# Marks of non-zero signs: 48 of 128 made on VectorE instead of ScalarE

## The chip, the core and the metric

The kernel runs on one core of a Trainium2 chip. The core has a matrix engine (TensorE, PE in the profile), VectorE (DVE), ScalarE (ACT), GpSimd (POOL) and a queue of transfers (SP). They run at the same time and wait for each other by semaphores. The metric is the device time of one execution in microseconds: 1664.34 us in the median of 3 runs of the kernel before (1660.66 to 1664.87).

## The reference

One decoder layer over x of shape (4, 512, 256): 4 batches, 512 rows, width 256. After each of three parts the input is added and a layer norm taken.

- Self-attention with 16 heads of width 16. Of each head's q, k and v only the 2 largest magnitudes of 16 are kept. The scores are causal, and of each row only the 64 largest stay in the softmax:

```python
topk_vals, topk_idx = jax.lax.top_k(scores, k_keep)          # k_keep = 64
sparse_scores = _scatter_last(jnp.full_like(scores, neg_inf), topk_idx, topk_vals)
attn = jax.nn.softmax(sparse_scores, axis=-1)
```

- Cross-attention to 64 context rows.
- A layer of 8 experts with gates for the top two of each row, whose hidden part is `gelu(xin @ w1 + b1)`.

## The kernel before

A query tile is 128 rows of a batch, with 4 per batch (`qt` 0 to 3), 16 in all. Its scores have W = 128, 256, 384 or 512 columns. Heads are taken two at a time: a pair `p`, 8 per tile, is one slot of the program. `timeline` writes the same slots for every engine, and in each slot sorts that engine's pieces by a number that stands beside each piece (`(5.2, running)`). An engine works through its list in that order; nothing is reordered at run time.

A pair goes through five slots, each the work of one kind: scores in slot p, classify in p + 1, select in p + 2, keep in p + 3, out in p + 4. Those past slot 7 fall into the next tile. What this is about is keep. The threshold of a row (its 64th largest score) has been found by VectorE (`rounds`) and given its side by GpSimd (`threshold`). Then

- ScalarE's `compare` (line 796) writes `over`, the sign of threshold minus score: 1, 0 or -1, in bf16, once per head;
- ScalarE's `apart_of` (line 805) writes `apart`, twice the absolute value of `over`, for both heads in one instruction. It is 2 where the sign is not zero and 0 where the score equals the threshold: the mark;
- VectorE's `running` (line 1339) takes a running sum of mark minus 2 per head, called `count`, so that ties at the threshold can be numbered; `left` (1346) works out how many ties are wanted, and `kept` (1353) writes the mask `keep`;
- ScalarE's `exps` (825) takes the exponentials, and GpSimd's `mask` (566) multiplies them by `keep`. TensorE turns them (1010) and multiplies by the values (1026).

In ScalarE's list the pieces of a slot stand thus: scores copied out (0.2), compare (1, 1.1), mark (1.15), exps (1.2, 1.3), in tiles 2 and 3 the second head's scores (1.9), turned probabilities copied out, copies for the later layers (4.05), signs and counts of the next pair (5.3), and last, in some slots, `gelus` (6, line 868). A gelu and an exponential need different tables, hence a table load of 1.28 us before each group.

The later layers of a tile run beside the attention of the two tiles behind it. `segment` spreads them over 13 steps: heads_o turned and multiplied by w_o in step 1, the norm's result x_all (1439) turned to x_t and multiplied to queries in step 2, the second attention's scores at the end of step 2 (line 1055), their softmax in step 3 (`m`, line 1497), and the experts with the gelus in steps 7 to 10, which fall into slots 2 to 5 of the second tile behind. The scores of step 2 and the experts' hidden parts share one bank (`psC`), so line 1055 waits for the last gelu of the tile before. In the first two tiles of batch 0 there is no such tile yet, and so no gelus.

GpSimd also gates the experts' inputs and hidden parts (616, 625). While a batch runs, VectorE, GpSimd and TensorE prepare the projections of the next (`sparse_next`, lines 1258 to 1271).

Of the kernel before, what the change touches and what calls it, by code (L numbers as in the profile page):

```python
# [20 lines left out]
QT = T // P  # L21
# [11 lines left out]
SLOTS = NH // 2  # L33
VW = HD + 1
SEARCHED = (0, 3)
# [12 lines left out]
class Linear:  # L48
# [11 lines left out]
        return Linear(self.reg, self.times * n, self.plus * n)  # L60

    __radd__, __rmul__ = __add__, __mul__


def half_of(b):
# [4 lines left out]
def val(n):  # L70

    if not isinstance(n, Linear):
        return n
    scaled = n.reg * n.times if n.times != 1 else n.reg
    return scaled + n.plus if n.plus else scaled


def wait(eng, sem, value):

    if isinstance(value, Linear) or value > 0:  # L80
        eng.wait_ge(sem, val(value))


def build(nc, a):
    nc.disable_value_cache = True
    with ExitStack() as ctx:
        def sb(name, shape, dt=F32):
            return ctx.enter_context(nc.sbuf_tensor(name, shape, dt))

        def sem(name):  # L90
            return ctx.enter_context(nc.semaphore(name))
# [50 lines left out]
        apart = sb("apart", [P, 2, 2, T], BF16)  # L142
        twos = sb("twos", [P, T], BF16)
        mark = [mark_all[:, k, :] for k in range(2)]
        over_all = sb("over", [P, 4, T], BF16)
# [28 lines left out]
        wanted = sb("wanted", [P, 2])  # L174
# [129 lines left out]
        counted = sem("counted")  # L304
# [7 lines left out]
        tallied = sem("tallied")  # L312
# [4 lines left out]
        over_ready = sem("over_ready")  # L317
        apart_ready = sem("apart_ready")
        keep_ready = sem("keep_ready")
# [173 lines left out]
        def _(pool):  # L493
# [81 lines left out]
            def flag(b, qt, p):  # L575

                s, r, v = 8 * (QT * b + qt) + p, p % 4, nc.gpsimd
                two = (P, 2, 8)
                pool.wait_ge(side_made, val(s + 1))
                if qt in SEARCHED:  # L580
                    pool.wait_ge(counted, val(4 * s + 4))
                else:
                    pool.wait_ge(tallied, val(2 * SLOTS * b + (SLOTS * (qt - 1) + p + 1)))
                v.tensor_tensor(ranks[:, r, :], side[:, r, :], positive[:, r, :], ALU.add).then_inc(flag_made, 1)
                pool.wait_ge(flag_made, val(s + 1))
                pool.sem_inc(pool_carried, 1)
                v.tensor_reduce(far[0:1, r:r + 1], ranks[:, r, :], mybir.AxisListType.XYZWC, ALU.max).then_inc(flag_ready, 1)
                wait(pool, found_ready, s - 1)
                v.tensor_tensor(dist_of[:, p % 2, :, :], iota8[:, :].unsqueeze(1).to_broadcast(two),
                                ranks[:, r, :].unsqueeze(2).to_broadcast(two), ALU.subtract).then_inc(flag_ready, 1)  # L590
# [42 lines left out]
            def attention(kind, b, qt, p):  # L633
                if kind == "scores":
                    ahead = [(qt, 0)] if qt == 0 and p == 0 else []
                    if p < SLOTS - 1:
                        ahead.append((qt, p + 1))
                    elif qt < QT - 1:
                        ahead.append((qt + 1, 0))
                    return [(0, lambda: [heads_of(b, *q) for q in ahead])]  # L640
                if kind == "classify":
                    return [(4, lambda: flag(b, qt, p))]
                if kind == "select":
                    return [(5.2, lambda: threshold(b, qt, p))]
                if kind == "keep":
                    return [(22, lambda: mask(b, qt, p, 0)), (22.1, lambda: mask(b, qt, p, 1))]
                return []
# [30 lines left out]
        def _(act):  # L678
# [82 lines left out]
            def counts(b, qt, p):  # L761


                W, s = (qt + 1) * P, 8 * (QT * b + qt) + p
                r = p % 4
                act.wait_ge(s_ready, val(2 * s + 2))
                wait(act, flag_made, s - 3)
                wait(act, sided_ready, 2 * (s - 1))
                for k in range(2):
                    nc.scalar.activation(signs[(2 * p + k) % 8][:, 0:W], S[(2 * p + k) % 8][:, 0:W], ACT.Sign, scale=-1.0,  # L770
                                         accum_out=balance[:, r, k:k + 1]).then_inc(counted, 1)
                if qt in SEARCHED:
                  for k in range(2):
                    act.wait_ge(counted, val(4 * s + k + 1))
                    nc.scalar.activation(no_signs[k][:, 0:W], signs[(2 * p + k) % 8][:, 0:W], ACT.Relu, scale=-1.0,
                                         accum_out=positive[:, r, k:k + 1]).then_inc(counted, 1)
                else:
                    act.wait_ge(counted, val(4 * s + 2))
                    act.sem_inc(counted, 2)
                wait(act, thresh_ready, s - 3)  # L780
                nc.scalar.activation(turn_to[:, r, :], balance[:, r, :], ACT.Sign, bias=lean[:, qt:qt + 1]).then_inc(turn_made, 1)
                nc.scalar.activation(side[:, r, :], balance[:, r, :], ACT.Relu, bias=reach[:, qt:qt + 1]).then_inc(side_made, 1)
# [17 lines left out]
            def apart_of(b, qt, p):  # L800

                W, s, h = (qt + 1) * P, 8 * (QT * b + qt) + p, 2 * p % 4
                act.wait_ge(over_ready, val(2 * s + 2))
                wait(act, keep_ready, 2 * (s - 1))
                nc.scalar.activation(apart[:, p % 2, :, 0:W], over_all[:, h:h + 2, 0:W], ACT.Abs, scale=2.0).then_inc(apart_ready, 1)  # L805
# [388 lines left out]
        def _(dve):  # L1194
# [105 lines left out]
            def then(ins):  # L1300

                ins.then_inc(step, 1)
                at[0] += 1
                return at[0]

            def after(number):

                dve.wait_ge(step, number)

            def classify(b, qt, p):  # L1310

                W, s, r, v, n = (qt + 1) * P, 8 * (QT * b + qt) + p, p % 4, nc.vector, {}

                def largest():
                    dve.wait_ge(s_ready, val(2 * s + 2))
                    wait(dve, exp_done, 2 * (s - 4) + 2)
                    then(v.tensor_reduce(neg_m[:, r, :], S_all[:, 2 * p % 8:2 * p % 8 + 2, 0:W], X, ALU.max, negate=True))  # L1317

                def tally():
                    dve.wait_ge(counted, val(4 * s + 2))  # L1320
                    wait(dve, flag_made, s - 3)
                    for k in range(2):
                        tallies = v.tensor_scalar(mark_c[k][:, 0:W], signs[(2 * p + k) % 8][:, 0:W], 0.0, 0.0,
                                                  ALU.is_lt, ALU.add, accum_out=positive[:, r, k:k + 1])
                    tallies.then_inc(tallied, 1)

                return [(2.1, tally), (2.2, largest)] if qt not in SEARCHED else [(2.2, largest)]

            def keep_first(b, qt, p):

                W, s, r, v, n = (qt + 1) * P, 8 * (QT * b + qt) + p, p % 4, nc.vector, {}
                o = [over[(2 * p + k) % 4] for k in range(2)]

                def running():
                    dve.wait_ge(twos_made, 1)
                    dve.wait_ge(apart_ready, val(s + 1))
                    wait(dve, keep_ready, 2 * s)
                    for k in range(2):
                        n[k] = then(v.tensor_tensor_scan(count[:, k, 0:W], apart[:, p % 2, k, 0:W], twos[:, 0:W],  # L1339
                                                         4.0 * KEEP - 2.0 * W, ALU.add, ALU.subtract))  # L1340

                def left():


                    after(n[1])
                    n["wanted"] = then(v.scalar_tensor_tensor(out=wanted[:, :], in0=count[:, :, W - 1], scalar=0.5,  # L1346
                                                              in1=balance1[:, r, :], op0=ALU.mult, op1=ALU.subtract))

                def kept():
                    after(n["wanted"])  # L1350
                    for k in range(2):
                        wait(dve, prob_ready, 2 * s + k - 1)
                        v.scalar_tensor_tensor(out=keep[k][:, 0:W], in0=count[:, k, 0:W], scalar=wanted[:, k:k + 1],  # L1353
                                               in1=o[k][:, 0:W], op0=ALU.is_ge, op1=ALU.is_gt).then_inc(keep_ready, 1)

                return [(5.2, running), (5.3, left), (5.5, kept)]
# [153 lines left out]
            def attention(kind, b, qt, p):  # L1510
                work = {"classify": classify, "select": select, "keep": keep_first}
                return work[kind](b, qt, p) if kind in work else []
# [126 lines left out]
```

## Time and profile before

| | |
|---|---|
| median of 3 runs | 1664.34 us |
| profiled execution | 1667.88 us, span 1666.1 us |
| busy VectorE, ScalarE | 81%, 70% of the span |
| busy TensorE, GpSimd | 74%, 55% |
| TensorE's granted clock, mean | 0.783 of full speed |

Busy time leaves out waits, branches and the issue of transfers. An engine's share is a mean over stretches of very different kinds, so the table by stretch and the waits tell more than the shares do. A timeline row has the start in us, the duration in us, the engine, the line and the operation, with the count of instructions merged in it; brackets give the idle time ahead of it and what ended it.

### The profile page before, as it was taken

The page shows a single profiled execution, that of the slowest core. Times are in us where ns is not written, and L with a number is a line of the kernel's source. Part 1 is how long each engine was busy: PE and PEld are TensorE (multiplying, and loading weights), DVE is VectorE, ACT ScalarE, POOL GpSimd, SP SyncE. Part 2 cuts the span into 40 slices and gives each one's busy share as a digit, 9 for nine tenths or more (in the row PEclk, how much of TensorE's full clock was granted, in tenths as well). Part 3 has the DMA queues.
Part 4 walks back from the last instruction along what each step waited for, and adds up shares of the span by engine and source line. Part 5 has one row for each costly group of instructions (what it writes and reads, how often), then busy time and mean ns, then how long its engine had stood idle before and what let it go on. Part 6 is the DMA issues. An engine that isn't in the chain of part 4 may idle for free. (4 is left out here: it accounts for less than half of the span.)

```text
span 1666.1 us, 25174 instructions
## 1 busy us (share of the span) xinstructions
PE 1234.8 (74%) x5963; PEld 946.3 (57%) x5963; DVE 1353.2 (81%) x3197; ACT 1166.5 (70%) x3186; POOL 915.9 (55%) x1492
## 2 busy tenths in 40 slices
PE   5357797786878787875677879677586778777587
PEld 3245575564756566564565647456465657556464
DVE  6689979988777999888868899999877586989711
ACT  1287787885878687785587877687597887886321
POOL 4547675543747685643546766563464665443323
PEclk8556697887878789696688879788597889897578
DMA  7000000000000000000000000000000000000000
GB/s 221 1 4 5 17 1 18 3 1 26 2 24 1 23 1 8 13 1 13 13 8 17 8 17 7 13 1 7 13 1 20 7 14 7 14 1 4 13 4 16
DMA packets 21853, 24.58 MB, mean 15 GB/s; under 512 B 3881, under 2 KB 19266, under 8 KB 21698
## 3 DMA queue, kind: packets, MB, share of 16 engines
q1 hardware_dynamic: 18128, 20.66, 4.0%
q10 hardware_dynamic: 3570, 2.24, 0.5%
q8 instruction: 49, 0.80, 0.2%
q14 instruction: 106, 0.87, 0.2%
HBM read 20.73 MB, written 2.17 MB: 14 GB/s over the span
## 5 line engine op out<-in xcount | busy, mean ns | idle before, releaser
L566 POOL TENSOR_TENSOR prob<-prob,keep 128x128 f32<-128x128 f32 (+3 forms) x256 | 251.7, 1002 | 165.0 <-DVE keep L1353 164.7
L999 PE MATMUL psSF<-k_t,q_h 128*128 128x256 f32 (+3 forms) x512 | 252.6, 598 | 97.9 <-ACT S_all L759 51.2
L598 POOL TENSOR_TENSOR thresh<-fetched,turn_to 128x2 f32<-128x2 f32 x96 | 68.3, 712 | 317.7 <-DVE fetched L1420 317.5
L1339 DVE TENSOR_TENSOR_SCAN count<-apart,twos 128x128 f32<-128x128 bf16 (+3 forms) x256 | 216.7, 888 | 18.0 <-ACT apart L805 12.8
L1010 PE MATMUL psPU<-ident,prob 128*128 128x128 f32 x640 | 132.2, 325 | 115.0 <-ACT prob_t L840 67.8
L1018 PE MATMUL psPU<-w_o,w_q 128*128 128x240 f32 x512 | 161.1, 466 | 53.3 <-DVE keep L1353 53.3
L796 ACT ACTIVATE over<-S_all,thresh 128x128 bf16<-128x128 f32 (+3 forms) x256 | 142.1, 564 | 83.3 <-POOL thresh L598 69.7
L1026 PEld LDWEIGHTS psO<-v_s,prob_t 128*128 128x128 f32 x1280 | 184.8, 220 | 11.8 <-issue 8.0
L1010 PEld LDWEIGHTS psPU<-ident,prob 128*128 128x128 f32 x640 | 90.1, 168 | 156.9 <-issue 82.4
L1026 PE MATMUL psO<-v_s,prob_t 128*128 128x17 f32 x1280 | 177.5, 277 | 0.1
L999 PEld LDWEIGHTS psSF<-k_t,q_h 128*128 128x128 f32 x512 | 103.1, 249 | 127.1 <-issue 65.1
L1018 PEld LDWEIGHTS psPU<-w_o,w_q 128*128 128x128 f32 x512 | 117.9, 246 | 93.3 <-issue 82.5
L1374 DVE MAX8 eight<-count 128x8 f32<-128x512 f32 (+2 forms) x332 | 156.7, 513 | 9.8
L1087 PE MATMUL psC<-x_in,w 128*128 128x128 f32 x960 | 149.8, 322 | 10.1 <-POOL x_in L616 10.1
L1087 PEld LDWEIGHTS psC<-x_in,w 128*128 128x128 f32 x960 | 144.5, 236 | 22.5 <-issue 20.7
L557 POOL TENSOR_TENSOR q_h<-q_t,head_rows 128x128 f32<-128x128 f32 x256 | 143.0, 579 | 1.5 <-ACT k_t L696 1.4
L840 ACT ACTIVATE prob_t<-psPU 128x384 f32<-128x384 f32 (+1 forms) x128 | 69.3, 541 | 101.5 <-PE psPU L1010 101.1
L1353 DVE SCALAR_TENSOR_TENSOR keep<-count,wanted,over 128x128 bf16<-128x128 f32 (+3 forms) x256 | 132.0, 557 | 4.8 <-DVE wanted L1346 0.3
L825 ACT ACTIVATE prob<-S_all,neg_m 128x128 f32<-128x128 f32 (+3 forms) x256 | 128.8, 550 | 0.7
L1099 PE MATMUL psSF<-w,hid_all 128*128 128x256 f32 x480 | 118.1, 390 | 0.0
L770 ACT ACTIVATE signs<-S_all 128x128 bf16<-128x128 f32 (+3 forms) x256 | 116.8, 461 | 0.1
L1317 DVE TENSOR_REDUCE neg_m<-S_all 128x2 f32<-128x256 f32 (+3 forms) x128 | 104.1, 813 | 9.9 <-ACT S_all L755 9.4
(205 smaller groups left out, 2963.9 us busy)
## 6 DMA issues: line engine op xcount, KB each, us to landing
gate_b<-gate_rows SPq DMA_DIRECT2D x16, 512.0 KB, 3.7
w<-in_w SPq DMA_DIRECT2D x2, 2048.0 KB
x_rows<-in_x SPq DMA_DIRECT2D x16, 128.0 KB, 2.2
out<-fin SPq DMA_DIRECT2D x16, 128.0 KB
x_n<-in_x_t SPq DMA_DIRECT2D x12, 128.0 KB, 3.7
w_qkv<-in_w_qkv SPq DMA_DIRECT2D x1, 768.0 KB, 5.9
prob_t<-in_x_t SPq DMA_DIRECT2D x4, 128.0 KB, 3.2
gate_b<-in_ctx_t ACTq DMA_DIRECT2D x4, 128.0 KB
```

The lines of the kernel that those rows point to most:

```text
L557: nc.gpsimd.tensor_tensor(q_h[h % 4][:, :], q_t[:, h // 8, ds(qtile(half_of(b), qt), P)], head_rows[:, h % 8, :], ALU.mult).then_inc(qh_re ...
L566: nc.gpsimd.tensor_tensor(E, E, keep[k][:, 0:W], ALU.mult).then_inc(prob_ready, 1)
L796: nc.scalar.activation(over[h % 4][:, 0:W], S[h % 8][:, 0:W], ACT.Sign, scale=-1.0, bias=thresh[:, p % 4, k:k + 1], accum_out=balance1[:, ...
L825: nc.scalar.activation(prob[h % 4][:, 0:W], S[h % 8][:, 0:W], ACT.Exp, bias=neg_m[:, p % 4, k:k + 1]).then_inc(exp_done, 1)
L999: nc.tensor.matmul(out, q_h[h % 4][:, :], k_t[:, h // 8, ds(half_of(b) * T, W)], start=True, stop=False)
L1010: mm = nc.tensor.transpose(psP[:, col + j * P:col + (j + 1) * P], prob[h % 4][:, j * P:(j + 1) * P], ident[:, :])
L1018: nc.tensor.matmul(psP[:, 0:WARM], w_q2[:, 0, 0:P], w_o[:, 0, 0:WARM], start=True, stop=True)
L1026: mm = nc.tensor.matmul(psO[:, h * VW:(h + 1) * VW], prob_t[k][:, j, :], v_s[:, ds(QT * half_of(b) + j, 1), h, :].rearrange("p t v -> p (t ...
L1087: mm = nc.tensor.matmul(up_ps(f, e)[:, g * P:(g + 1) * P], w_1[:, e, c, g * P:(g + 1) * P], x_in(f, e)[:, c, :], start=(c == 0), stop=(c = ...
L1339: n[k] = then(v.tensor_tensor_scan(count[:, k, 0:W], apart[:, p % 2, k, 0:W], twos[:, 0:W], 4.0 * KEEP - 2.0 * W, ALU.add, ALU.subtract))
L1353: v.scalar_tensor_tensor(out=keep[k][:, 0:W], in0=count[:, k, 0:W], scalar=wanted[:, k:k + 1], in1=o[k][:, 0:W], op0=ALU.is_ge, op1=ALU.is ...
L1374: v.max(eight[:, k, :], y[k][:, 0:W]).then_inc(picked, 1)
```

## The change

48 of the 128 pairs get their marks from VectorE: those whose keep falls into slots 2 to 5, unless the tile whose scores are made there is the fourth. Slot 2 holds pair 7 of the tile before, slots 3 to 5 hold pairs 0 to 2. VectorE writes the same values (2 where `over` is not 0) into the same buffer, and waits for `over_ready` in place of `apart_ready`. The marks' semaphore is now counted only over ScalarE's share, by `so_far`. The tests of who counts the signs (`scalar_counts`) say what `qt in SEARCHED` said, so nothing moves by them.

```diff
+GELU_SLOTS = range(2, 6)
+def scalar_marks(qt, p):
+
+    return (SLOTS * qt + p + 3) // SLOTS % QT == QT - 1 or (p + 3) % SLOTS not in GELU_SLOTS
+def so_far(test, wanted, b, qt, p):
+
+    return sum(test(q // SLOTS % QT, q % SLOTS) is wanted for q in range(SLOTS * (QT * b + qt) + p + 1))
...
             def apart_of(b, qt, p):
 
                 W, s, h = (qt + 1) * P, 8 * (QT * b + qt) + p, 2 * p % 4
+                if not scalar_marks(qt, p):
+                    return
                 act.wait_ge(over_ready, val(2 * s + 2))
...
                 def running():
                     dve.wait_ge(twos_made, 1)
-                    dve.wait_ge(apart_ready, val(s + 1))
+                    if scalar_marks(qt, p):
+                        dve.wait_ge(apart_ready, so_far(scalar_marks, True, b, qt, p))
+                    else:
+                        h = 2 * p % 4
+                        dve.wait_ge(over_ready, 2 * s + 2)
+                        wait(dve, keep_ready, 2 * (s - 1))
+                        after(then(v.tensor_scalar(apart[:, p % 2, :, 0:W], over_all[:, h:h + 2, 0:W], 0.0, 2.0,
+                                                   ALU.not_equal, ALU.mult)))
                     wait(dve, keep_ready, 2 * s)
```

The order of instructions on ScalarE in batch 1, slot 4 of the second tile, from the last gelu to the copy of the turned heads, before:

```order
L868 ACTIVATE hid_all<-psC,b 128x128
L755 ACTIVATE S_all<-psSF 128x2x256 [waits exp_done,s_made]
L796 ACTIVATE over,balance<-S_all,thresh 128x256 [waits keep_ready,thresh_ready] x2
L805 ACTIVATE apart<-over 128x2x256 [waits keep_ready,over_ready]
L825 ACT_TABLE_LOAD [waits prob_turned]
L825 ACTIVATE prob<-S_all,neg_m 128x256 [waits over_ready]
L825 ACTIVATE prob<-S_all,neg_m 128x256 [waits prob_turned,over_ready]
L836 ACTIVATE prob_t<-psPU 128x2x256 [waits pv_done,prob_turned]
L846 ACTIVATE heads_t<-psB 128x256 [waits g1_turn]
```

The same place on ScalarE in the changed kernel, whose lines are numbered some 18 to 20 higher:

```order
L888 ACTIVATE hid_all<-psC,b 128x128
L773 ACTIVATE S_all<-psSF 128x2x256 [waits exp_done,s_made]
L814 ACTIVATE over,balance<-S_all,thresh 128x256 [waits keep_ready,thresh_ready] x2
L845 ACT_TABLE_LOAD [waits prob_turned]
L845 ACTIVATE prob<-S_all,neg_m 128x256 [waits over_ready]
L845 ACTIVATE prob<-S_all,neg_m 128x256 [waits prob_turned,over_ready]
L856 ACTIVATE prob_t<-psPU 128x2x256 [waits pv_done,prob_turned]
L866 ACTIVATE heads_t<-psB 128x256 [waits g1_turn]
```

The mark is gone and all behind it has moved up by one place. On VectorE the same slot reads, before (the running sum is a SCALAR_TENSOR_TENSOR here and a TENSOR_TENSOR_SCAN in the trace):

```order
L1420 TENSOR_REDUCE fetched<-found 128x2 [waits thresh_ready]
L1339 SCALAR_TENSOR_TENSOR count<-apart,twos 128x256 [waits keep_ready,apart_ready,twos_made]
L1339 SCALAR_TENSOR_TENSOR count<-apart,twos 128x256
L1346 SCALAR_TENSOR_TENSOR wanted<-count,balance 128x2 [waits step]
L1353 SCALAR_TENSOR_TENSOR keep<-count,wanted,over 128x256 [waits prob_ready,step]
```

and in the changed kernel, same slot of VectorE:

```order
L1447 TENSOR_REDUCE fetched<-found 128x2 [waits thresh_ready]
L1362 TENSOR_SCALAR apart<-over 128x2x256 [waits keep_ready,over_ready,twos_made]
L1366 SCALAR_TENSOR_TENSOR count<-apart,twos 128x256 [waits keep_ready,step]
L1366 SCALAR_TENSOR_TENSOR count<-apart,twos 128x256
L1373 SCALAR_TENSOR_TENSOR wanted<-count,balance 128x2 [waits step]
L1380 SCALAR_TENSOR_TENSOR keep<-count,wanted,over 128x256 [waits prob_ready,step]
```

VectorE has one instruction more, between the search's result and the running sum, and the sum waits for it (`step`).

## Rows read from the trace of the kernel before

**Rows 1.** The page: busy us of each engine, share of the span, instructions.
```profile
PE 1234.8 (74%) x5963; PEld 946.3 (57%) x5963; DVE 1353.2 (81%) x3197; ACT 1166.5 (70%) x3186; POOL 915.9 (55%) x1492
```

**Rows 2.** Stretches: length, busy PE, PEld, DVE, ACT, POOL; PEclk, DMA share, GB/s.
```profile
83.00:124.00 41.00, 24.63 (x86) 17.15 (x86) 35.72 (x155) 34.45 (x147) 19.23 (x60) 0.56 0.01 4
424.00:466.00 42.00, 35.45 (x213) 30.86 (x212) 29.64 (x96) 37.44 (x120) 26.15 (x53) 0.89 0.00 1
496.00:540.00 44.00, 38.15 (x193) 30.80 (x193) 34.56 (x67) 36.72 (x97) 33.61 (x55) 0.82 0.01 2
577.00:628.00 51.00, 44.59 (x227) 35.85 (x228) 46.92 (x83) 41.27 (x97) 39.95 (x55) 0.84 0.00 1
1347.00:1394.00 47.00, 38.24 (x218) 30.45 (x217) 34.85 (x75) 40.56 (x98) 32.19 (x56) 0.95 0.01 2
```

**Rows 3.** VectorE's waits: us in total, times, longest us.
```profile
DVE m L1497 <- PE psC L1055: 47.4, 11, 9.2
DVE count L1339 <- ACT apart L805: 12.8, 7, 3.1
```

**Rows 4.** ScalarE's marks by shape: count | busy us, mean ns | idle before us.
```profile
L805 ACT ACTIVATE apart<-over 128x256 bf16<-128x256 bf16 x32 | 13.3, 416 | 1.0
L805 ACT ACTIVATE apart<-over 128x512 bf16<-128x512 bf16 x32 | 20.2, 630 | 1.0
L805 ACT ACTIVATE apart<-over 128x768 bf16<-128x768 bf16 x32 | 27.0, 843 | 1.0
L805 ACT ACTIVATE apart<-over 128x1024 bf16<-128x1024 bf16 x32 | 33.8, 1057 | 1.0
```

**Rows 5.** VectorE's nearest operations: ns min/median/max by line; the tally by shape, as above.
```profile
L1387 DVE TENSOR_SCALAR dist<-dist x94: 157/165/1585, 80.6 to 1563.6; 128x16 f32<-128x16 f32 x94
...
L1403 DVE TENSOR_SCALAR mark<-signs,shut,low x16: 366/376/779, 268.2 to 1414.6; 128x384 bf16<-128x384 bf16 x16
...
L1323 DVE TENSOR_SCALAR_CACHE_REDUCE mark_c<-signs 128x256 bf16<-128x256 bf16 x64 | 24.1, 412 | 2.2 <-ACTq L779 2.2
L1323 DVE TENSOR_SCALAR_CACHE_REDUCE mark_c<-signs 128x384 bf16<-128x384 bf16 x64 | 32.6, 546 | 5.4 <-ACTq L779 5.4
```

**Rows 6.** Timeline, 88 to 93 us: start us, us, engine, line, operation, xcount.
```profile
88.16 0.42 ACT L805 ACTIVATE apart<-over 128x256 bf16<-128x256 bf16 x1
...
92.17 0.74 DVE L1339 TENSOR_TENSOR_SCAN count<-apart,twos 128x128 f32<-128x128 bf16 x2
92.94 0.16 DVE L1346 SCALAR_TENSOR_TENSOR wanted<-count,balance 128x2 f32<-128x2 f32 x1
```

**Rows 7.** Timeline, 421 to 423 us, VectorE and GpSimd.
```profile
421.55 1.58 DVE L1387 TENSOR_SCALAR dist<-dist 128x16 f32<-128x16 f32 x1
...
421.70 1.40 POOL L616 TENSOR_TENSOR x_in<-x_t,gate_b 128x256 f32<-128x256 f32 x2
```

**Rows 8.** Timeline, 515 to 538 us, batch 1, tile 1 stretch.
```profile
515.87 0.37 ACT L846 ACTIVATE heads_t<-psB 128x256 f32<-128x256 f32 x1
...
516.29 2.08 PE L1040 MATMUL psB<-w_o,heads_t 128*128 128x256 f32 x4 [1.72 <-ACT heads_t L846]
...
525.17 1.81 DVE L1339 TENSOR_TENSOR_SCAN count<-apart,twos 128x256 f32<-128x256 bf16 x2 [3.12 <-ACT apart L805]
...
537.27 1.23 DVE L1497 TENSOR_REDUCE m<-psC 128x16 f32<-128x1024 f32 x1 [3.56 <-PE psC L1055]
```

**Rows 9.** Timeline, 447 to 462 us, batch 1, tile 0 stretch.
```profile
447.72 0.80 DVE L1439 TENSOR_SCALAR x_all<-res,mv,rstd 128x256 f32<-128x256 f32 x1
...
448.58 0.44 PE L1034 MATMUL psB<-ident,x_all 128*128 128x128 f32 x2 [0.49 <-DVE x_all L1439]
...
450.48 0.37 ACT L846 ACTIVATE x_t<-psB 128x256 f32<-128x256 f32 x1
...
450.90 2.08 PE L1047 MATMUL psB<-x_t,w_q 128*128 128x128 f32 x8 [1.88 <-ACT x_t L846]
...
460.69 1.22 DVE L1497 TENSOR_REDUCE m<-psC 128x16 f32<-128x1024 f32 x1 [5.37 <-PE psC L1055]
```

More of the change, by code:

```diff
@@ L62, with scalar_counts @@
     __radd__, __rmul__ = __add__, __mul__
+GELU_SLOTS = range(2, 6)
+def scalar_counts(qt, p):
+    return qt in SEARCHED
+def scalar_marks(qt, p):
+    return (SLOTS * qt + p + 3) // SLOTS % QT == QT - 1 or (p + 3) % SLOTS not in GELU_SLOTS
+def so_far(test, wanted, b, qt, p):
+    return sum(test(q // SLOTS % QT, q % SLOTS) is wanted for q in range(SLOTS * (QT * b + qt) + p + 1))
 def half_of(b):
@@ L579, in flag @@
                 pool.wait_ge(side_made, val(s + 1))
-                if qt in SEARCHED:
-                    pool.wait_ge(counted, val(4 * s + 4))
+                if scalar_counts(qt, p):
+                    pool.wait_ge(counted, 4 * s + 4)
                 else:
-                    pool.wait_ge(tallied, val(2 * SLOTS * b + (SLOTS * (qt - 1) + p + 1)))
+                    pool.wait_ge(tallied, so_far(scalar_counts, False, b, qt, p))
                 v.tensor_tensor(ranks[:, r, :], side[:, r, :], positive[:, r, :], ALU.add).then_inc(flag_made, 1)
@@ L771, in counts @@
                                          accum_out=balance[:, r, k:k + 1]).then_inc(counted, 1)
-                if qt in SEARCHED:
+                if scalar_counts(qt, p):
                   for k in range(2):
@@ L1325, in tally @@
                     tallies.then_inc(tallied, 1)
-                return [(2.1, tally), (2.2, largest)] if qt not in SEARCHED else [(2.2, largest)]
+                return [(2.2, largest)] if scalar_counts(qt, p) else [(2.1, tally), (2.2, largest)]
             def keep_first(b, qt, p):
```

## The prediction

> **What bounds the kernel now.** I read the page's busy shares first: VectorE 1353.2 us of a span of 1666.1, ScalarE 1166.5 [rows 1]. VectorE is the fullest engine and gets more work, ScalarE less, so by averages the change loses. It has to be read where it acts. The change touches three stretches per batch: slots 2 to 5 while query tile 0, 1 or 2 has its scores made. I call them the tile 0, tile 1 and tile 2 stretch.
>
> The table by stretch came next [rows 2]. In the tile 0 stretch of batch 0 (83 to 124, no gelus yet) VectorE is busy 35.72 of 41 us, in the tile 2 stretch of batch 1 (577 to 628) 46.92 of 51, ScalarE 41.27. In the tile 0 and tile 1 stretches of batch 1 it is the other way: VectorE 29.64 of 42 and 34.56 of 44, ScalarE 37.44 and 36.72. The tile 2 stretch of batch 3 (1347 to 1394) has 34.85 and 40.56 of 47. So there are two kinds of stretch, and the same mark costs in one and pays in the other.
>
> The waits say what ends there [rows 3]. VectorE waits 47.4 us, 11 times, for the second attention's scores (m, from TensorE), and 12.8 us, 7 times, for the marks themselves. The first is a wait for ScalarE at one remove: those scores go into the bank that the gelus read, and TensorE may not start them before the last gelu.
>
> **What is moved.** 48 of the 128 marks: by the order, 16 of 2x128 elements, 16 of 2x256, 12 of 2x384 and 4 of 2x512. On ScalarE one takes 416, 630, 843 or 1057 ns [rows 4]. Sum: 6.7 + 10.1 + 10.1 + 4.2 = 31.1 us less busy time, a ninth of it (3 + 4 marks, 3.6 us) in batch 0 before the first gelu, where nothing waits for ScalarE.
>
> **What a mark costs on VectorE.** No row shows it. It is an operation with one bf16 source, a bf16 result and two constants. Below, the nearest rows are the addition of 8 to 16 distances, 165 ns in the median, and the one-source bf16 operation that gives the sides in the search, 376 ns in the median for 384 elements with two scalars read from memory [rows 5]. Between them lie 211 ns for 368 elements, part of it for the scalars. Above, there is the tally of signs, one bf16 source with a sum: 412 ns for 256 and 546 for 384 elements, 1.05 ns for each further element [rows 5]. Low end: 165 ns plus a quarter of that pace, as the 384-element row allows (165 + 0.26 x 384 = 265, the rest for its two scalars): 230, 300, 365 and 430 ns. High end at the tally's pace: 412, 680, 950 and 1220. I take the low end, being nearest to the row that is the same kind of instruction. Each mark adds one hand-over within VectorE, since the count waits for it: some 0.04 us, as between a count's end (92.17 + 0.74 = 92.91) and the start at 92.94 of what waits for it [rows 6]. So 0.27, 0.34, 0.41 and 0.47 us; in sum 4.3 + 5.4 + 4.9 + 1.9 = 16.5 us more on VectorE, 7.2 + 11.5 + 11.9 + 5.0 = 35.6 at the high end.
>
> The Trainium skill (VectorE: DVE Perf Modes, on the TRN2 errata) gives 58 cycles plus a quarter of the elements for such an operation, so 127 to 327 ns; the sum would be an estimated 11.5 instead of 16.5 us. No run here shows that form.
>
> **Where the mark costs.** In stretches that VectorE bounds it comes on top whole. In batch 0, tile 0, the mark was ready at 88.16 + 0.42 = 88.58 and its count started only at 92.17 [rows 6]: what ScalarE saves there nobody waits for. Costs: batch 0 tile 0: 3 x 0.27 = 0.8; batch 0 tile 1: 0.27 + 3 x 0.34 = 1.3; tile 2 of batches 1 and 2: 0.34 + 3 x 0.41 = 1.6 each, of which I take back 0.7 once, since scores copied out sooner start the next expert sooner there. That is 4.6 us. Also, VectorE and GpSimd hold each other up: a 16-element operation that takes 165 ns took 1.58 us when two products of GpSimd, 1.40 us together, ran beside it [rows 7]. The scan that now follows meets the same holds, so most of this only moves from the count to the mark. I add 0.1 us for each of the 15 marks in these stretches: 1.5. Costs: 6.1 us.
>
> The Trainium skill (SBUF — State Buffer, on the two separate sides) says that the loser of that port blocks for the other's whole instruction, and that only VectorE's two-port modes and two-source operations take it. That speaks against the change, for the mark would be a taker; rows 7 agree with it. By it each mark is one more try for the port, and the extra GpSimd slot between mark and count is not free: an estimated 3 us in place of my 1.5.
>
> **Where it pays.** Tile 1 of batches 1 to 3. In batch 1, VectorE stands 3.12 us idle until a mark ends, ahead of its count at 525.17, and 3.56 us before m at 537.27 [rows 8]. Before both, ScalarE works without a pause except on TensorE, and TensorE in turn stood 1.72 us until ScalarE's copy of 515.87 (heads_t) [rows 8]; behind that copy TensorE goes through w_o to the next expert, for whose result the gelus wait. So a mark taken from ScalarE ahead of the copy brings the whole ring forward. What goes is 0.63 us and as much of a hand-over as on VectorE, 0.04; three marks lie in the ring, 2.0 us per stretch, 6.0 in all. VectorE's own added 0.34 stands where it waited. The fourth mark, in slot 2, goes for nothing: there the gelus wait for TensorE, whose work hangs on VectorE.
>
> Tile 0 of batches 1 to 3. The wait for m at 460.69 is 5.37 us [rows 9], but what leads to it from 450.90 is TensorE without a pause, starting from ScalarE's copy of x_t at 450.48. ScalarE could start that 3 x 0.44 = 1.3 us sooner. Its input, though, comes from VectorE: x_all ends at 448.52, its transposes at 449.02, about 449.1 with the hand-over, and VectorE now carries 0.47 + 0.27 = 0.74 more before it. New start 449.85 in place of 450.48: 0.6 us, 1.8 in all.
>
> Tile 2 of batches 0 and 3 (ScalarE 40.56 of 47 us [rows 2]): a mark takes 0.84 + 0.04 from ScalarE, and behind it there stands the copy of the second head's scores, for which TensorE waits before the next expert. I let two of three marks through, since here VectorE's searches bound a slot or two: 1.75 each, 3.5 in all. The other mark of note, in the last slot 2 (after 1566), I cost at nothing: VectorE's 0.47 there against an exp that comes 1 us sooner.
>
> **Sum.** 6.1 - 6.0 - 1.8 - 3.5 = -5.2 us. The profiled execution took 1667.88 us around its span of 1666.1, so 1662.7 on its scale; the median of the runs is 1664.34, 3.5 below, so 1659.1. What is late next in a tile 1 stretch is TensorE's ring itself, and VectorE once its waits of some 8 us are used up.
>
> **Rivals.**
> Nothing comes of it. For it: ScalarE itself waits for TensorE in these stretches, and TensorE's granted clock was 0.82 to 0.95 of full speed there [rows 2], a mix of its levels of 1.2 and 2.4 GHz, so that what ScalarE gives back may be waited away; against it: TensorE's 1.72 us for heads_t. If half of the gains pass and the port takes 3 instead of 1.5 us: 7.6 - 5.7 = +1.9, with all gains but tile 0's and tile 2's +1.6; I put it at 1666, between -2 and +4 us.
>
> More comes of it. For it: waits of 3 to 5 us before m in one stretch after another, and 31.1 us taken from the engine that leads to them. If tile 0 passes 1.3 + 1.06 us and tile 2 all three marks (2.6), the gains are 6.0 + 7.1 + 5.2 = 18.3, less 6.1: 12.2. Half of what this adds over the forecast's 5.2 gives -8.7 us: 1656.
>
> Slower: the mark runs at the tally's pace. Place: the same 15 marks in VectorE's stretches. They cost 3 x 0.45 + (0.45 + 3 x 0.72) + 2 x (0.72 + 3 x 0.99) = 11.3 us and 1.5 for the port. Tile 0's x_all comes 1.26 + 0.45 = 1.7 us later, past its 1.4 us of room, so +0.3 three times; tile 2 of batches 0 and 3 keeps 1 us each, tile 1 its 2.0. Sum 11.3 + 1.5 + 0.9 - 2 - 6 = +5.7: 1670. It decides once a mark of 2x256 takes over 0.65 us. Against it stand the 376 ns for 384 elements.
>
> That the marks don't move is excluded: the order shows all 48.
>
> **How the numbers follow.** Forecast 45%, nothing 26%, more 17%, slower 12%. What a measurement of this kernel tells from no change is 0.3%, 5.0 us. The forecast lies at that bound: 26 points beyond it, 19 within. Nothing: 3 faster, 22 within, 1 slower. More: 17 faster. Slower: 11, and 1 within. So 0.46, 0.42 and 0.12. Range 1652 to 1668: down to where most of "more" is held, up to where the high-end mark is only half felt.
>
> **What would show it.** A mark on VectorE of 0.23, 0.30, 0.37 and 0.43 us in the median, stretched ones beside GpSimd products. The wait for apart gone from tile 1 and a shorter one for over in its place; m's wait shorter by some 2 us in tile 1, under 1 in tile 0. The tile 0 stretch of batch 0 longer by 0.8 us. Marks of over 0.65 us for 2x256 would make it wrong, and so would a tile 1 stretch that does not shorten: then the ring runs through TensorE and not through ScalarE.

## The result, and the profile after

The changed kernel takes 1655.02 us in the median of 11 runs (1649.34 to 1657.92), the kernel before 1664.02 in 11 runs beside it. The ratio is 0.9948, with a 95% interval of 0.9933 to 0.9964: faster by 0.5%, some 8.7 us. The forecast was 1659.1 in a range of 1652 to 1668; its gain was 5.2 us.

The page of the changed kernel, busy us by engine, answering to [rows 1]:

```profile
PE 1217.8 (74%) x5963; PEld 934.1 (57%) x5963; DVE 1368.8 (83%) x3245; ACT 1138.0 (69%) x3138; POOL 910.3 (55%) x1492
```

48 instructions went from ScalarE to VectorE. ScalarE is busy 28.5 us less, VectorE 15.6 more. The fullest engine became fuller and the kernel faster.

VectorE's waits of the changed kernel (us in total, times, longest), answering to [rows 3]:

```profile
DVE m L1524 <- PE psC L1075: 37.5, 11, 8.7
DVE den L1472 <- PE psO L1046: 25.6, 8, 11.4
DVE apart L1362 <- ACT over L814: 6.9, 4, 3.1
DVE apart L1362 <- issue: 2.2, 2, 1.9
```

The 12.8 us for marks are gone and 6.9 us for what the mark is made of (over) stand in their place. The wait for m fell from 47.4 to 37.5 us here and to 38.8 in a second trace of the changed kernel. It is not a sure sign of ScalarE's relief: with the change but for batch 0's first seven marks it is 44.8 and 42.7 us, though that kernel is no slower.

The marks on VectorE and the counts behind them in the changed kernel, by shape (busy us, mean ns, idle time ahead):

```profile
L1366 DVE TENSOR_TENSOR_SCAN count<-apart,twos 128x256 f32<-128x256 bf16 x64 | 46.7, 770 | 0.5
L1366 DVE TENSOR_TENSOR_SCAN count<-apart,twos 128x128 f32<-128x128 bf16 x64 | 23.7, 412 | 0.6
...
L1362 DVE TENSOR_SCALAR apart<-over 128x512 bf16<-128x512 bf16 x16 | 14.3, 894 | 8.4 <-ACT over L814 6.1 <-issue 2.2
...
L1362 DVE TENSOR_SCALAR apart<-over 128x768 bf16<-128x768 bf16 x12 | 5.9, 488 | 0.8 <-ACT over L814 0.8
...
L1362 DVE TENSOR_SCALAR apart<-over 128x256 bf16<-128x256 bf16 x16 | 5.6, 348 | 0.0
```

The same counts in the kernel before:

```profile
L1339 DVE TENSOR_TENSOR_SCAN count<-apart,twos 128x256 f32<-128x256 bf16 x64 | 51.9, 851 | 15.5 <-ACT apart L805 12.7 <-issue 2.9
L1339 DVE TENSOR_TENSOR_SCAN count<-apart,twos 128x128 f32<-128x128 bf16 x64 | 27.2, 467 | 0.0
```

The means of the marks (348, 894, 488 ns) lie above the forecast's, but the counts behind them got shorter by 3.5 and 5.2 us. In some places the hold by GpSimd moved from the count to the mark; in others, shown below, it came on top.

One traced execution must not be taken for the difference. The two that are shown lie 18.5 us apart, twice what the medians say. From the last count on, where the two kernels have the same work left, they read (length, busy PE, PEld, DVE, ACT, POOL, PEclk, DMA share, GB/s), before and then after:

```profile
1570.00:1666.00 96.00, 76.26 (x371) 59.24 (x370) 21.14 (x52) 21.26 (x54) 32.97 (x47) 0.75 0.03 9
```

```profile
1562.00:1647.00 85.00, 66.26 (x369) 51.46 (x368) 20.68 (x53) 20.50 (x52) 32.14 (x46) 0.84 0.03 10
```

The same work took 96 us at a granted clock of 0.75 and 85 us at 0.84. Some 0.8 of these 11 us lie in the last count and keep themselves. The other 10 lie behind them, where the granted clock was 0.77 and 0.86, and so 10 of the 18.5 us go with TensorE's clock and not with the marks. VectorE's longest wait there shows it: before, in the changed kernel, and in a second trace of the changed kernel:

```profile
1594.94 0.26 DVE L1445 RECIPROCAL den<-psO 128x16 f32<-128x16 f32 x1 [18.74 <-PE psO L1026]
```

```profile
1579.16 0.26 DVE L1472 RECIPROCAL den<-psO 128x16 f32<-128x16 f32 x1 [11.43 <-PE psO L1046]
```

```profile
1586.23 0.26 DVE L1472 RECIPROCAL den<-psO 128x16 f32<-128x16 f32 x1 [17.41 <-PE psO L1046]
```

The changed kernel has it both ways. What sets the clock of this end in a given run is not shown. So what follows compares medians of runs and, for stretches, groups of traces.

### The profile page after: what moved, and what is told of

Read it like the earlier page. It is cut to its first block and busy times, and to the rows that moved or that the text cites. A ratio compares the mean times of both kernels' runs of the same rounds, so it can differ in the third digit from the quotient of the medians.

```text
span 1647.5 us, 25175 instructions
## 1 busy us (share of the span) xinstructions
PE 1217.8 (74%) x5963; PEld 934.1 (57%) x5963; DVE 1368.8 (83%) x3245; ACT 1138.0 (69%) x3138; POOL 910.3 (55%) x1492
## 5 line engine op out<-in xcount | busy, mean ns | idle before, releaser
L1019 PE MATMUL psSF<-k_t,q_h 128*128 128x256 f32 (+3 forms) x512 | 248.2, 589 | 94.9 <-ACT S_all L777 51.6
L1366 DVE TENSOR_TENSOR_SCAN count<-apart,twos 128x128 f32<-128x128 bf16 (+3 forms) x256 | 208.2, 855 | 1.7
L1046 PEld LDWEIGHTS psO<-v_s,prob_t 128*128 128x128 f32 x1280 | 181.7, 217 | 12.8 <-issue 9.9
L1046 PE MATMUL psO<-v_s,prob_t 128*128 128x17 f32 x1280 | 174.2, 274 | 0.0
L1019 PEld LDWEIGHTS psSF<-k_t,q_h 128*128 128x128 f32 x512 | 101.4, 245 | 123.9 <-issue 64.4
L1107 PEld LDWEIGHTS psC<-x_in,w 128*128 128x128 f32 x960 | 141.1, 232 | 24.3 <-issue 23.0
```

What stands on the lines that cost most here:

```text
L1019: nc.tensor.matmul(out, q_h[h % 4][:, :], k_t[:, h // 8, ds(half_of(b) * T, W)], start=True, stop=False)
L1046: mm = nc.tensor.matmul(psO[:, h * VW:(h + 1) * VW], prob_t[k][:, j, :], v_s[:, ds(QT * half_of(b) + j, 1), h, :].rearrange("p t v -> p (t ...
L1107: mm = nc.tensor.matmul(up_ps(f, e)[:, g * P:(g + 1) * P], w_1[:, e, c, g * P:(g + 1) * P], x_in(f, e)[:, c, :], start=(c == 0), stop=(c = ...
```

## Experiments

All ratios are to the kernel before in runs on the same chip, with 95% intervals. First the two halves of the change.

**Relief alone.** ScalarE no longer makes the 48 marks, VectorE makes none either: its count reads the signs themselves, so those counts are not the real ones.

```diff
-                        after(then(v.tensor_scalar(apart[:, p % 2, :, 0:W], over_all[:, h:h + 2, 0:W], 0.0, 2.0,
-                                                   ALU.not_equal, ALU.mult)))
+                        of = apart[:, p % 2, k, 0:W] if scalar_marks(qt, p) else over_all[:, 2 * p % 4 + k, 0:W]
```

> Left out: the 48 moved marks are made by nobody; VectorE's running sums of those pairs read the signs themselves, so the mask differs from the reference. This is ScalarE's relief without VectorE's cost. Theory A (the ring through ScalarE and TensorE ends the tile 1 and tile 0 stretches; a mark on VectorE costs only where VectorE bounds): 12 to 18 us faster than before, and the difference to the changed kernel (9 us faster) is small, 4 to 8 us. Theory B (VectorE bounds nearly everywhere, so its added busy time counts whole, some 20 us): about 25 us faster. Theory C (the gain is chance of TensorE's clock or of the run): within 5 us of the changed kernel's time, with no order between the two.

Measured: 1654.01 us, 0.9936 [0.9911, 0.9961]: 10.6 us faster, where 12 to 18 were expected.

**Cost alone.** ScalarE makes all 128 marks as before, and VectorE makes the 48 over again.

```diff
-                if not scalar_marks(qt, p):
-                    return
...
-                        dve.wait_ge(over_ready, 2 * s + 2)
-                        wait(dve, keep_ready, 2 * (s - 1))
+                        dve.wait_ge(apart_ready, s + 1)
```

> ScalarE makes all 128 marks as before, and VectorE writes the 48 again with the same values: VectorE's cost without ScalarE's relief. Theory A: 4 to 10 us slower than before, most of it in the tile 0 and 1 stretches of batch 0 and tile 2 of batches 1 and 2, next to nothing in tile 1 of batches 1 to 3 except where the mark now follows ScalarE's late one. Theory B: 15 to 20 us slower. Theory C: unchanged within 3 us.

Here VectorE's mark also waits for ScalarE's, which it does not do in the changed kernel. Measured: 1665.84 us, 1.0023 [1.0006, 1.0040], at the low end of the 4 to 10 us expected. Its waits on VectorE:

```profile
DVE m L1521 <- PE psC L1073: 46.8, 11, 8.7
...
DVE apart L1359 <- ACT apart L823: 21.9, 8, 3.8
```

The added marks cost 3.8 us and the relief is worth 10.6. Their sum of -6.8 us is what the change does within the intervals. So the gain comes from ScalarE's relief. The sum of the waits for m does not show it: it is 46.8 us while ScalarE keeps its marks and still 44.5 in the relief alone. That m waits for ScalarE at one remove is argued from the chain of instructions and not shown by these sums. The costs of VectorE as a bound everywhere (15 us and more) are out.

**The same rule for fewer stretches.** Each kernel below changes the rule that names the marks for VectorE, and nothing else. For tile 1 alone:

```diff
-def scalar_marks(qt, p):
+def scalar_marks(b, qt, p):
 
-    return (SLOTS * qt + p + 3) // SLOTS % QT == QT - 1 or (p + 3) % SLOTS not in GELU_SLOTS
+    now, slot = divmod(SLOTS * (QT * b + qt) + p + 3, SLOTS)
+    return not (slot in GELU_SLOTS and now % QT == 1)
```

In the others the last condition is `now % QT == 0`, `== 2`, `in (0, 1)`, `in (1, 2)`; tiles 0 and 2 have `in (0, 2) and now >= 2`; without the first two, `now % QT < QT - 1 and now >= 2`; all marks, `True` in place of the whole.

> Marks on VectorE in the tile 1 stretches alone (16 of the 48). Theory A: most of the gain stands here, 5 to 8 us faster. Theory B, gain in proportion to the marks moved: 3 us. My forecast's terms: 1.3 us of cost in batch 0 and 6.0 of gain, 4.7 us faster.

> As the changed kernel, but the 7 marks ahead of the first gelu (batch 0, tiles 0 and 1) stay on ScalarE. Theory A: those 7 only cost, so 1.5 to 3 us faster than the changed kernel, 10.5 to 12 us faster than before. If relief of ScalarE paid there too: no gain or a loss against the changed kernel.

> Marks on VectorE in the tile 0 stretches alone (16 of 48, the last of them in slot 2 behind the last tile). My forecast's terms: 0.8 + 0.3 us of cost in batch 0 and 1.8 of gain: 1 us faster. Theory A2 (after the tile 1 run gave nothing, the gain must stand in tiles 0 and 2): 3 to 5 us faster. Theory D (the stretches don't add up: a stretch's relief counts only if the one before was relieved too, since TensorE and GpSimd carry the lag on): no change, as with tile 1 alone.

> Marks on VectorE in the tile 2 stretches alone (16 of 48). My forecast's terms: 2.5 to 3.2 us of cost in batches 1 and 2, 0.8 for the port, 3.5 of gain: no change. Theory A2: 4 to 7 us faster. Theory D: no change.

> As the changed kernel without batch 0's first two tiles and without the tile 1 stretches. If tile 1 gives nothing by itself (as its run alone says): as fast as without_first_two, 10 us faster than before. If its marks pay beside the others (forecast's 6 us, Theory D): 4 to 6 us faster than before only.

> All 128 marks on VectorE. Theory A: outside slots 2 to 5 of tiles 0 to 2 VectorE bounds, so the other 80 marks cost 0.3 to 0.5 us each, some 30 us of busy time and 15 to 25 us of time: 8 to 15 us slower than before. If marks cost little anywhere because VectorE's waits take them: as fast as the changed kernel.

> VectorE makes the marks of the tile 0 and tile 1 stretches in every batch, ScalarE those of tile 2. Additive theory (each stretch keeps its own gain: in the traces so far 0 per tile 0 stretch, about 3 us per tile 1 stretch of batches 1 to 3, 4 us in tile 2 of batches 0 and 3 together; 0.7 and 1.0 us lost in batch 0): 1.7 - 9 = some 7 us faster, 0.9955 of before. Theory that the stretches only pay together (tile 0 alone, tile 1 alone and tile 2 alone gave 1.002 to 1.003, all three 0.995): 1.000 to 1.002. Theory of an offset per build (two builds with the same work differ by some 0.3% for reasons unrelated to the marks): anywhere between.

> VectorE makes the marks of the tile 1 and tile 2 stretches in every batch, ScalarE those of tile 0. Additive theory: 1.0 lost in batch 0, 9 gained in tile 1 and 4 in tile 2, so 0.993 of before. If only the three together pay: 1.000 to 1.002. If one pair is what pays (tile 1 with tile 2, whose stretches follow each other), this run has the gain of 0.5% and the run with tiles 0 and 1 has not.

> The changed kernel once more, unchanged, beside the others. It was measured at 0.9948 of before in a session of its own. If the same build gives the same ratio again, 0.993 to 0.997; if ratios of this size hang on the session or the chip, outside of that. Its trace also gives second lengths of the stretches: tile 1 of batches 1 to 3 together 113 us in its first trace and 118 to 120 in the other kernels with tile 1's marks on VectorE; by the additive theory some 118 here.

> The kernel with batch 0's first seven marks left on ScalarE once more, unchanged. It was measured at 0.9937. By the two stretches' lengths it should be 1.7 us (0.1%) faster than the changed kernel, so 0.9935 to 0.994 if the changed kernel gives 0.995 here; an offset per session would move both alike.

Measured. The clock is the mean granted clock over each kernel's runs, less that of the kernel before beside it:

| marks on VectorE in | median us | ratio [95%] | clock, difference |
|---|---|---|---|
| tile 0 | 1664.33 | 1.0021 [1.0005, 1.0036] | -0.003 |
| tile 1 | 1664.79 | 1.0021 [1.0000, 1.0041] | -0.007 |
| tile 2 | 1667.05 | 1.0030 [1.0010, 1.0050] | -0.004 |
| tiles 0 and 2, not batch 0's tile 0 | 1661.87 | 0.9990 [0.9972, 1.0008] | -0.001 |
| tiles 1 and 2 | 1660.49 | 0.9992 [0.9975, 1.0009] | -0.004 |
| tiles 0 and 1 | 1654.11 | 0.9957 [0.9941, 0.9973] | +0.002 |
| all three (the change, again) | 1653.51 | 0.9950 [0.9933, 0.9967] | +0.001 |
| all three, but not batch 0's first two tiles | 1651.21 | 0.9937 [0.9916, 0.9958] | -0.002 |
| the same, again | 1652.46 | 0.9935 [0.9912, 0.9959] | 0.000 |
| all 128 marks | 1675.55 | 1.0084 [1.0059, 1.0109] | -0.007 |

What follows. Both kernels that were run twice came back within 0.02%, closer than their intervals of 0.2% either way promise; so nothing here speaks for a difference between sessions. Whether two builds with the same work can differ by some 0.3%, a rival that was written down ahead of the last runs, was not tested: it would take a kernel whose marks stay where they are and whose code differs. All 128 marks on VectorE lose 0.8%: the choice of slots matters. But the stretches do not add up. Tile 1's marks are worth -0.64% beside tile 0's, -0.38% beside tile 2's, -0.54% beside both (the late versions), and alone they are +0.21%. Tile 0's marks are worth -0.64% beside tile 1's and +0.21% alone. Tile 2's give only -0.07% beside both others.

I had expected tile 1 to pay by itself (5 to 8 us), and that fell in the runs. Tiles 0 and 1 together measured what the sum of their terms said (some 7 us), tiles 1 and 2 did not (0.993 expected). The traces show where the time of each stretch went.

**Stretch by stretch, over 11 traces.** Each stretch is measured from the count in slot 1, just ahead of it, to the count in slot 1 of the next tile (batch 0's tile 0 from its first mark or count). The first of its marks, in slot 2, is then inside, and so is what the slots behind win back. In us, means and ranges, for the kernels without and with the marks of that stretch on VectorE (the two halves and all 128 marks left aside):

| stretches | without | with | difference | forecast |
|---|---|---|---|---|
| tile 0, batch 0 | 36.3 (7 traces, all alike) | 37.3 (4, 37.3 to 37.4) | +1.0 | +0.8 |
| tile 1, batch 0 | 63.4 (6, 62.7 to 63.6) | 64.8 (5, 64.4 to 65.1) | +1.3 | +1.3 |
| tile 0, batches 1 to 3, sum | 234.8 (4, 233.7 to 235.6) | 236.1 (7, 233.9 to 238.1) | +1.2 | -1.8 |
| tile 1, batches 1 to 3, sum | 216.9 (4, 214.8 to 217.9) | 209.3 (7, 206.0 to 212.6) | -7.6 | -6.0 |
| tile 2, batches 1 and 2, sum | 201.4 (4, 201.1 to 201.8) | 203.9 (7, 203.5 to 204.2) | +2.5 | +2.5 |
| tile 2, batches 0 and 3, sum | 183.2 (4, 182.9 to 183.8) | 179.6 (7, 178.5 to 180.9) | -3.6 | -3.5 |
| the last pair, from keep to keep | 6.5 (4) | 7.0 (7) | +0.4 | 0 |

To the forecast's column belong 1.5 us for the port. The measured differences add up to -4.8 us. The medians of the changed kernel say -8.7 and -8.3, each to about 2.7, and the sum of the traces is good to some 3 us; so the two do not contradict each other, but up to 4 us of the gain are found in no stretch. Tile 1 is the one that pays: its two groups of traces do not overlap, and in the trace of tile 1's marks alone it is shorter too (211.4).

**Why tile 0 gives nothing.** In the changed kernel, batch 1, tile 0, answering to [rows 9]:

```profile
448.82 0.80 DVE L1466 TENSOR_SCALAR x_all<-res,mv,rstd 128x256 f32<-128x256 f32 x1 [0.41 <-POOL rstd L591]
...
450.31 0.37 ACT L866 ACTIVATE x_t<-psB 128x256 f32<-128x256 f32 x1
450.73 1.77 PEld L1067 LDWEIGHTS psB<-x_t,w_q 128*128 128x128 f32 x8 [0.85 <-ACT x_t L866]
...
460.44 1.22 DVE L1524 TENSOR_REDUCE m<-psC 128x16 f32<-128x1024 f32 x1 [3.74 <-PE psC L1075]
```

The copy x_t now starts 1.49 us after x_all instead of 2.76: VectorE leads here and ScalarE no longer does, as forecast. But x_all is later by VectorE's own marks. Counted from the keep ahead of the stretch, x_all starts 0.8 us later with tile 0's marks (forecast 0.74), and x_t only 0.1 us sooner, not 0.6, even in the 14 stretches where nothing else goes wrong. In the other 7 x_t is 1.0 us later. For these, look at TensorE a slot earlier, at the expert matmuls. In the kernel before, with VectorE's wait behind them:

```profile
432.69 1.42 POOL L616 TENSOR_TENSOR x_in<-x_t,gate_b 128x256 f32<-128x256 f32 x2
433.56 2.02 PE L1087 MATMUL psC<-x_in,w 128*128 128x128 f32 x16 [0.48 <-POOL x_in L616]
```

```profile
439.86 0.26 DVE L1445 RECIPROCAL den<-psO 128x16 f32<-128x16 f32 x1 [3.61 <-PE psO L1026]
```

and in the second trace of the changed kernel (the last row is the stretch of time in which its matmuls run, columns as above: the granted clock is 0.55):

```profile
433.78 1.41 POOL L634 TENSOR_TENSOR x_in<-x_t,gate_b 128x256 f32<-128x256 f32 x2
434.65 3.56 PE L1107 MATMUL psC<-x_in,w 128*128 128x128 f32 x16 [1.25 <-POOL x_in L634]
```

```profile
442.48 0.26 DVE L1472 RECIPROCAL den<-psO 128x16 f32<-128x16 f32 x1 [5.14 <-PE psO L1046]
```

```profile
434.70:438.20 3.50, 3.50 (x17) 3.38 (x17) 2.43 (x9) 2.40 (x6) 2.96 (x10) 0.55 0.00 0
```

TensorE stands 1.25 instead of 0.48 us before GpSimd's x_in arrives, and both halves of the change lengthen this wait. Counted from the same keep, x_in starts 0.46 us later with tile 0's marks (at 15.3 instead of 14.8 us), since VectorE's mark in slot 2 delays the mask and what GpSimd does behind it; the cost alone has this too. And TensorE is done with its work ahead sooner (at 14.6 to 14.9 instead of 15.0 to 15.4 us), since ScalarE's mark is gone; the relief alone has this too. Then the 16 matmuls run at the lower of TensorE's two levels (1.2 GHz), 3.56 instead of 2.02 us, and everything behind them is 1.5 us later. Without tile 0's marks moved this happens in 0 of 12 stretches, with them in 7 of 21 (the 16 matmuls at 3.4 to 3.6 us in all seven); chance alone would put all seven there about once in 37 times. Of the two halves, the cost alone had it in one of three stretches, at a wait of 0.79 us and with ScalarE's marks in place; the relief alone in none of three, at 0.87 to 1.26. So the longer wait goes with the lower level, but does not decide it: 14 stretches with as long a wait kept the higher one. Over the 21 stretches it makes 0.4 to 0.5 us each, which is what tile 0 loses.

**What stays open.** Tile 0's marks alone cost what their rows of the table add up to (2.6 us, measured 3.5). Tile 1 or 2 alone measure slower than theirs (-6.3 and -1.1 us, measured +3.5 and +5.0), and gaps of 10 and 6 us are as large as the whole gain of the change. With each of the three TensorE's clock is lower than in the kernel before, by 0.003 to 0.007. Within the runs of one kernel, 0.01 less of it goes with 5.7 us more (207 runs), so a clock lower by this much would go with some 2 to 4 us of each. Which of the two leads to the other is not shown. At equal clock the three alone stand at +1.2, -1.8 and +2.3 us, tiles 0 and 1 at -6.5, tiles 1 and 2 at -3.7 and the change at -7.2, each to about 3 us. (The traced run of tile 1 alone, 1659.88 us, was the second fastest of its 12.) That is nearer to a sum, but not one. In tile 0 a longer wait of TensorE is followed at times by its lower level; that this makes up the whole interaction is not shown, and a difference from build to build is not excluded.

## Why the prediction was right, by its steps

**What a mark costs: right where nothing holds it.** Marks that no product of GpSimd held up took 0.23, 0.28 to 0.30, 0.35 to 0.36 and 0.43 us; the forecast had 0.23, 0.30, 0.365 and 0.43. But of the 16 marks of 2x256 the median was 0.73 us, over the 0.65 that the forecast had named as the sign of "slower": most of them stand beside a product of GpSimd. That did not make the kernel slower, since 9 of the 16 lie in tile 1 of batches 1 to 3, where VectorE had waited. The Trainium skill's row for such an operation (VectorE: DVE Perf Modes, on the TRN2 errata, 127 to 327 ns) is too low for each by some 100 ns; the same section says under its table that this row comes out low and that the measured fixed part is about 150 cycles, not 58. By that page's 150 cycles the estimate is 223, 290, 356 and 423 ns, and the trace agrees.

**The hold by GpSimd: the sum too dear, the form only partly right.** In batch 1, tile 2, after and then before:

```profile
570.29 1.39 POOL L634 TENSOR_TENSOR x_in<-x_t,gate_b 128x256 f32<-128x256 f32 x2
...
570.58 2.99 DVE L1362 TENSOR_SCALAR apart<-over 128x512 bf16<-128x512 bf16 x1
...
571.80 1.62 POOL L550 TENSOR_TENSOR top_n<-top_n 128x768 bf16<-128x768 bf16 x1
...
573.61 1.27 DVE L1366 TENSOR_TENSOR_SCAN count<-apart,twos 128x256 f32<-128x256 bf16 x2
```

```profile
576.75 1.39 POOL L616 TENSOR_TENSOR x_in<-x_t,gate_b 128x256 f32<-128x256 f32 x2
...
577.05 3.97 DVE L1339 TENSOR_TENSOR_SCAN count<-apart,twos 128x256 f32<-128x256 bf16 x2
...
578.26 1.62 POOL L532 TENSOR_TENSOR top_n<-top_n 128x768 bf16<-128x768 bf16 x1
```

A mark of 0.30 us took 2.99, ten times as long, until both of GpSimd's products were over. But the count behind it then ran in 1.27 instead of 3.97. Mark and count end 4.30 us after their start, 0.33 more than the count alone: the mark's own price. The trace agrees with the Trainium skill (SBUF — State Buffer, on the two separate sides) that the loser is blocked for a whole instruction of the other, here for several in a row. But it is not always blocked only once. In batch 2's slot 2 of tile 1 the mark of 0.23 took 1.85 us ahead of a count that had not been held before, and mark and counts together took 1.89 us longer than the counts did; in batch 0's slot 3 of tile 2 the mark was stretched (0.54 for 0.36) and so was the first count behind it (1.36 for 0.96). Over all 48 pairs mark and counts together take 21.6 us longer than the counts did, against the 16.5 of the forecast's marks. In the 15 pairs that the forecast charged it is 5.5 us against 5.3 without the port: the 1.5 us for the port were not felt there. Nor were the 3 us that the forecast had estimated by the Trainium skill's reading.

**Batch 0: right.** Tile 0 lost 1.0 us (forecast 0.8) and tile 1 1.3 (1.3). Leaving those seven marks on ScalarE took both back in the traces and measured 0.9936 against 0.9949 (each the mean of two), in the direction and of the size expected, though the intervals overlap.

**Tile 1: right in place, somewhat too small.** In the changed kernel, answering to [rows 8]:

```profile
502.74 0.29 DVE L1362 TENSOR_SCALAR apart<-over 128x512 bf16<-128x512 bf16 x1 [0.66 <-ACT over L814]
...
513.15 0.37 ACT L866 ACTIVATE heads_t<-psB 128x256 f32<-128x256 f32 x1
...
513.57 1.13 PE L1060 MATMUL psB<-w_o,heads_t 128*128 128x256 f32 x4 [1.67 <-ACT heads_t L866]
...
521.03 0.74 DVE L1362 TENSOR_SCALAR apart<-over 128x512 bf16<-128x512 bf16 x1
...
531.31 1.23 DVE L1524 TENSOR_REDUCE m<-psC 128x16 f32<-128x1024 f32 x1 [1.30 <-PE psC L1075]
```

The wait for the mark (3.12 us, ahead of the count at 525.17 before) is gone from the stretch's fourth pair, whose mark now starts at 521.03 without a wait, and TensorE still waits 1.67 for heads_t: the ring turns as it did, only faster. The first holds in all seven traces with tile 1's marks moved, in batches 1 and 2 (0 to 0.6 us instead of 1.9 to 3.2); in batch 3 a wait of 2.0 to 3.2 us for the signs has taken the place of one of 3.0 to 3.8. The wait for m fell by 2.3 us here (forecast some 2), but that is this trace: in the six others it is 3.0 us four times, 3.6 and 1.2. The step sized the gain at 2.0 us per stretch; it measured 2.5. Part of this trace's gain is the clock, since the four matmuls of w_o ran in 1.13 instead of 2.08 us. Not all of it: with tile 1's marks alone they ran slowly as before, and that stretch was still shorter, 40.6 us from its first count to the one behind it against 43.3 (41.3 to 43.8 in the other traces without):

```profile
515.43 0.37 ACT L868 ACTIVATE heads_t<-psB 128x256 f32<-128x256 f32 x1
...
515.85 2.07 PE L1062 MATMUL psB<-w_o,heads_t 128*128 128x256 f32 x4 [1.67 <-ACT heads_t L868]
```

**Tile 0: wrong.** 1.8 us were forecast, and on the mean of the traces 1.2 were lost, though their ranges overlap. That VectorE takes over the lead was right, and so was the 0.74 us that it carries more. The start of x_t was read off one stretch in which it stood later behind x_all than on the mean of the 12 without (2.76 against 2.54 us), so that little of its 0.6 us was there to be won; and the step took all else to stay, while TensorE's wait for x_in grew at both ends and its clock fell behind it in a third of the stretches.

**Tile 2: right.** Forecast 3.2 - 0.7 lost in batches 1 and 2 and 3.5 won in batches 0 and 3; measured 2.5 and 3.6. Only the split was off: batch 3 gave 2.8 us and batch 0 0.8, instead of 1.75 each.

**The last mark.** It was put at nothing and takes its 0.4 us; what follows from it behind that cannot be told from the clock of the kernel's end.

**The total.** Forecast -5.2, measured -8.7 and, the second time, -8.3 by the ratio. By the stretches it is -4.8: tile 1's gain was 1.6 us too small in the forecast and the port 1.5 too dear, and tile 0's 1.8 us came out as a loss of 1.2; these cancel nearly, and that is luck. What lies between -4.8 and the medians was not forecast, and its cause stays open. The rival "more" had the size, 1656, but by tile 0 and a third mark of tile 2: it is not what happened. "Slower" fell with the marks' effect and not with their median, and "nothing" with tile 1, though its reason, that TensorE's clock takes time back, was seen in tile 0.

Of the two kernels and all those tried, the one without batch 0's first seven marks is the fastest, 1651.21 and 1652.46 us.

## What to carry to other kernels

Work moved onto the fullest engine can pay: look for the stretches where that engine waits, and follow its wait through the second engine to the third. Price a gain also by what an engine that is now done sooner waits for next. Where stretches are compared, let them begin ahead of the first instruction that was added: a boundary behind it leaves its cost out. And before two traces are subtracted, compare a stretch that the change does not touch: here it held 10 of 18.5 us.

## What the runs showed of the hardware

A short VectorE operation beside GpSimd's products can take ten times its time (2.99 us for 0.30). In that place the operation behind it was then spared (1.27 us instead of 3.97); elsewhere the hold came on top (1.85 us for 0.23, with nothing spared behind). TensorE's granted clock lay between 0.774 and 0.800 in the runs of these kernels, whose work is nearly the same. Within the runs of one kernel 0.01 of it goes with 5.7 us, so that such a spread is worth more than this whole change. An idle time of 1.24 to 1.53 us ahead of TensorE's 16 matmuls was followed by the lower level in 7 of 21 stretches, and one of 0.35 to 0.74 in none of 12; with the cost alone it was one of three at 0.79 to 1.16. Moving a mark of 0.4 us can thus be followed by 1.5 us on an engine that takes no part in it.
